# A decoder layer on eight cores: attention values turned into SBUF, their division moved to GpSimd, bias halves interleaved, and the order of work laid anew

**Profile.** One profiled execution on the slowest core, in us unless ns is written; L12 is line 12 of the kernel. 1 busy time (PEld: TensorE's weight loads), 2 busy tenths in 40 slices (PEclk: granted clock), 3 DMA queues, 4 the chain that ended last, 5 costly groups with the idle time before them and its releaser, 6 DMA issues.

```text
span 214.3 us, 7615 instructions; the slowest of 8 cores (212.8 to 214.3 us)
## 1 busy us (share of the span) xinstructions
PE 191.0 (89%) x3038; PEld 132.3 (62%) x3038; DVE 184.1 (86%) x395; ACT 148.9 (69%) x346; POOL 123.0 (57%) x195
## 2 busy tenths in 40 slices
PE   0549879999999999999999999999999999869962
PEld 0447445777766676567578667766876756435741
DVE  1496988999996998999599989979989999997893
ACT  2558998879799678689666838876794877546420
POOL 3134696299979946372825282766558547875400
PEclk9999999999999999999999999999999999987998
DMA  3889997223420000000000000000000000000001
GB/s 48 179 195 347 298 263 156 58 52 70 97 56 3 3 3 5 3 0 5 3 0 3 28 3 5 3 0 3 3 29 26 5 0 3 24 3 0 24 24 50
DMA packets 15433, 11.15 MB, mean 52 GB/s; under 512 B 6371, under 2 KB 14628, under 8 KB 15398
## 3 DMA queue, kind: packets, MB, share of 16 engines
q1 hardware_dynamic: 15398, 10.67, 19.4%
HBM read 6.99 MB, written 1.05 MB: 38 GB/s over the span
## 4 chain that ended last, share of the span: by engine, by line
PE 54%; DVE 25%; ACT 9%; issue 6%; POOL 3%; DMA 2%; SPq 1%; ACTq 0%; POOLq 0%; DVEq 0%
PE work L1861 7%; PE work L1841 4%; PE work L1712 4%; PE work L1736 4%; PE score L1826 4%; PE work L1885 3%; PE work L1865 3%; PE work L1693 3%; ACT probs L771 2%; DVE negmax_A L1296 2%; PE work L1717 2%; PE work L1871 2%; PE work L1740 2%; PE score L1807 2%; DVE negmax_B L1296 2%
## 5 line engine op out<-in xcount | busy, mean ns | idle before, releaser
L771 ACT ACTIVATE probs<-score 128x512 f32<-128x512 f32 x64 | 34.0, 603 | 4.8 <-PE score L1826 4.6
L1861 PE MATMUL work<-wgu,biasT 128*128 128x512 f16 (+1 forms) x84 | 20.1, 362 | 0.6 <-ACT biasT L719 0.5
L449 POOL TENSOR_TENSOR mlp<-mlp 128x704 f32<-128x704 f32 x7 | 11.7, 1676 | 14.9 <-ACT mlp L700 14.9
L1296 DVE TENSOR_REDUCE negmax_A<-score 128x8 bf16<-128x1024 f32 x16 | 18.9, 1215 | 0.5 <-PE score L1784 0.5
L1296 DVE TENSOR_REDUCE negmax_B<-score 128x8 bf16<-128x1024 f32 x16 | 18.8, 1213 | 0.3 <-PE score L1784 0.3
L1885 PE MATMUL work<-wd,bias_q 128*128 128x256 f16 x96 | 13.0, 289 | 2.9 <-ACT bias_q L719 2.9
L719 ACT ACTIVATE bias_q<-work 128x256 f16<-128x256 f32 (+1 forms) x16 | 7.8, 496 | 9.1 <-PE work L1871 8.9
L449 POOL TENSOR_TENSOR biasT<-biasT 128x256 f32<-128x256 f32 x7 | 5.1, 730 | 15.4 <-DVE biasT L1234 15.4
L1885 PEld LDWEIGHTS work<-wd,bias_q 128*128 128x128 f16 x96 | 9.4, 102 | 5.9 <-issue 3.5
L1861 PEld LDWEIGHTS work<-wgu,biasT 128*128 128x128 f16 x84 | 7.4, 98 | 7.3 <-issue 1.3
L452 POOL TENSOR_TENSOR mlp<-mlp 128x704 f32<-128x704 f32 x7 | 11.7, 1678 | 0.1
(11 more groups left out here) (248 smaller groups left out, 613.7 us busy)
## 6 DMA issues: line engine op xcount, KB each, us to landing
bias_rows<-biasT SPq DMA_DIRECT2D x16, 64.0 KB, 3.6
raw_qk<-raw_v_A SPq DMA_DIRECT2D x16, 64.0 KB, 2.1
out<-outt SPq DMA_DIRECT2D x8, 128.0 KB, 1.7
ctxt<-ctx SPq DMA_DIRECT2D x1, 896.0 KB, 14.4
mlp<-w_down SPq DMA_DIRECT2D x1, 704.0 KB, 9.1
mlp<-w_gate SPq DMA_DIRECT2D x1, 640.0 KB, 9.5
mlp<-w_up SPq DMA_DIRECT2D x1, 640.0 KB, 11.8
raw_qk<-wqk_a SPq DMA_DIRECT2D x1, 512.0 KB, 5.9
```

Of the source, the lines that this page charges most:

```text
L449: nc.gpsimd.tensor_tensor(y, y, c, ALU.add).then_inc(sem(f"{name}_up"), 1)
L771: nc.scalar.activation(probs[:, k % SLOTS, :], score[p], ACT.Exp).then_inc(sem("probs"), 1)
L1296: nc.vector.tensor_reduce(negmax[OF[s]][b % 2][:, 2 * pair:2 * pair + 2, 0:HB], two.rearrange("p (b h t) -> p b h t", b=2, h=HB), AX_X, AL ...
L1861: nc.tensor.matmul(out2, xqT[b % 2][:, 0, k, :], wgu[:, wx, k, :, c0:c1], start=(k + wx == 0), stop=False)
```

**Timings so far.**

| what | value |
|---|---|
| median of 3 runs | 217.39 us |
| the profiled execution's own time | 216.13 us |
| its span on the slowest core | 214.3 us |
| TensorE busy | 191.0 us (89%) |
| VectorE busy | 184.1 us (86%) |
| ScalarE busy | 148.9 us (69%) |
| GpSimd busy | 123.0 us (57%) |
| chain that ended last | PE 54%, DVE 25%, ACT 9%, issue 6%, POOL 3% |

**Reference program.**

```python
x = x + attn(layernorm(x))                       # causal, with a relative bias (stage L, A)
x = x + xattn(layernorm(x), ctx, ctx, mask)      # cross attention (stage B, C)
x = x + ffn(layernorm(x))                        # fp4-rounded x, weights and h, width 704 (stage D, E)

def attn(...):                                   # xattn alike, with the mask in place of the bias
    att = softmax(q @ k.T / sqrt(D) + rel_bias)  # per head
    y = (att @ v)                                # [heads, tokens, 16], side by side to [tokens, 256]
    return y @ W_proj + b_proj

def ffn(x):
    gate, y = fp4(x) @ fp4(w_gate).T, fp4(x) @ fp4(w_up).T
    return fp4(silu(gate) * y) @ fp4(w_down).T
```

**Patch.** The turn of the values' bank writes a new SBUF tile `turned` and frees the bank itself; the reciprocals read `turned`; the product is GpSimd's; VectorE's second turn follows as a step of its own (`turn_A`, `turn_B`) further down its list. `divide_rows` is GpSimd's; `turn_values` and `turn_rows` are VectorE's.

```diff
+        turned = {s: sb(f"turned_{s}", [P, 2 * D]) for s in "AB"}
...
+            def divide_rows(b, s):
+                pool.wait_ge(sem(f"{s}_rsum"), b + 1)
+                if b:
+                    pool.wait_ge(sem(f"{s}_att"), b)
+                if b == 0 and s == "B":
+                    pool.wait_ge(sem("w5_lo"), 1)
+                tokens = turned[s][:, :].rearrange("p (n w) -> p n w", w=32)
+                nc.gpsimd.tensor_tensor(rows[s][:, :].rearrange("p (n w) -> p n w", w=DH), tokens[:, :, 0:DH],
+                                        rsum[s][:, :].unsqueeze(2).to_broadcast([P, H, DH]), ALU.mult).then_inc(sem(f"{s}_rows"), 1)
...
-            def divide_by_sum(b, s):
+            def turn_values(b, s):
                 dve.wait_ge(sem("pv_done"), 2 * (pv_used(b, s) + 1))
                 n = work_of(b, (s, "pv"))
-                if b == 0 and s == "B":
-                    dve.wait_ge(sem("w5_lo"), 1)
-                nc.vector.transpose(work[n][:, :], work[n][:, :]).then_inc(sem(f"{s}_turned"), 1)
-                dve.wait_ge(sem(f"{s}_turned"), b + 1)
-                tokens = work[n][:, :].rearrange("p (n w) -> p n w", w=32)
+                if b:
+                    dve.wait_ge(sem(f"{s}_rows"), b)
+                nc.vector.transpose(turned[s][:, :], work[n][:, :]).then_inc(sem(f"work{n}_free"), 1)
+                dve.wait_ge(sem(f"work{n}_free"), work_used(b, (s, "pv")) + 1)
+                tokens = turned[s][:, :].rearrange("p (n w) -> p n w", w=32)
                 nc.vector.reciprocal(rsum[s][:, :], tokens[:, :, DH]).then_inc(sem(f"{s}_rsum"), 1)
-                dve.wait_ge(sem(f"{s}_rsum"), b + 1)
-                nc.vector.tensor_tensor(rows[s][:, :].rearrange("p (n w) -> p n w", w=DH), tokens[:, :, 0:DH],
-                                        rsum[s][:, :].unsqueeze(2).to_broadcast([P, H, DH]), ALU.mult).then_inc(sem(f"work{n}_free"), 1)
-                dve.wait_ge(sem(f"work{n}_free"), work_used(b, (s, "pv")) + 1)
+
+            def turn_rows(b, s):
+                dve.wait_ge(sem(f"{s}_rows"), b + 1)
                 if b >= 2:
                     dve.wait_ge(sem({"A": "A_attT_lo", "B": "C_attT_lo"}[s]), b - 1)
                 nc.vector.transpose(att[s][b % 2][:, :], rows[s][:, :]).then_inc(sem(f"{s}_att"), 1)
```

The bias of stage A is put into the score banks in two 16-bit halves x, for two pairs of banks. The pairs were opened one after the other; now the second opening does its own first half and both second halves, the first bank pair's among them:

```diff
                 if s == "A":
-                    for x in range(2):
+                    for x, which in ((0, 0),) if pair == 0 else ((0, 1), (1, 0), (1, 1)):
                         for j in QUAD:
-                            for p in (2 * pair, 2 * pair + 1):
+                            for p in (2 * which, 2 * which + 1):
```

`USES` and the lists of TensorE, VectorE, ScalarE and GpSimd are all in another order. The steps are the same but for the new ones. The ends of two lists, as an instance; TensorE's:

```diff
             D_gate_up(6, 0)
             D_gate_up(6, 1)
-            D_gate_up(6, 2)
             C_proj(7)
-            E_hT0(4)
             E_hT1(4)
+            D_gate_up(6, 2)
```

and VectorE's, where `hu_last` and `hr_last` scale and round the two parts of the last sequence's h:

```diff
             gated(7, 0)
-            store_output(4)
             gated(7, 1)
             hu_last(0)
+            gated(7, 2)
+            store_output(4)
+            store_output(5)
             E_hT1(6)
+            hu_last(1)
             E_hT0(6)
             hr_last(0)
-            gated(7, 2)
-            store_output(5)
-            hu_last(1)
-            E_hT0(7)
             hr_last(1)
             store_output(6)
+            E_hT0(7)
             E_hT1(7)
             store_output(7)
```

More of the change, by code:

```diff
@@ L559, in _ @@
             round_batch(DOWN, 2)
+            rsqrt_L(6)
             nmA(2)
-            rsqrt_C(0)
-            scale_x(0)
             round_x(0, 0)
             rsqrt_A(2)
+            round_x(0, 1)
+            rows_A(3)
+            rsqrt_C(0)
+            rows_B(1)
+            scale_x(0)
             low_C(1)
-            rsqrt_L(6)
-            round_x(0, 1)
+            round_x(0, 2)
+            rows_A(4)
             nmC(1)
-            round_x(0, 2)
+            rsqrt_C(1)
+            round_x(1, 0)
+            scale_x(1)
+            round_x(1, 1)
             low_A(3)
-            round_x(1, 0)
+            round_x(1, 2)
+            low_A(4)
             nmA(3)
             rsqrt_A(3)
[L574 to L579, removed]
             round_h(0, 0)
@@ L582, in _ @@
             round_h(0, 1)
+            rows_B(2)
             round_h(0, 2)
+            rsqrt_A(4)
             low_C(2)
-            rsqrt_A(4)
+            rsqrt_L(7)
             nmC(2)
+            rows_A(5)
+            rsqrt_C(2)
             round_x(2, 0)
+            rows_B(3)
+            scale_x(2)
             round_x(2, 1)
-            rsqrt_C(2)
-            scale_x(2)
             round_x(2, 2)
+            low_C(3)
             round_h(1, 0)
-            low_A(5)
-            low_C(3)
+            nmC(3)
             round_h(1, 1)
             round_h(1, 2)
-            nmC(3)
+            low_A(5)
             rsqrt_C(3)
+            scale_x(3)
+            round_x(3, 0)
+            round_x(3, 1)
             nmA(5)
-            round_x(3, 0)
+            round_x(3, 2)
             rsqrt_A(5)
-            scale_x(3)
-            round_x(3, 1)
+            rows_B(4)
             low_C(4)
-            round_x(3, 2)
+            rows_A(6)
+            nmC(4)
             round_h(2, 0)
-            nmC(4)
             round_h(2, 1)
-            low_A(6)
             round_x(4, 0)
             round_x(4, 1)
+            low_A(6)
+            rsqrt_C(4)
+            rows_A(7)
+            scale_x(4)
+            round_h(2, 2)
             nmA(6)
-            round_h(2, 2)
+            round_x(4, 2)
             rsqrt_A(6)
             low_A(7)
-            rsqrt_C(4)
-            scale_x(4)
             nmA(7)
-            round_x(4, 2)
+            rsqrt_A(7)
+            rows_B(5)
             round_h(3, 0)
             low_C(5)
-            rsqrt_A(7)
             round_h(3, 1)
@@ L999, in _ @@
             exps_B(1, 3)
-            take_piece(5)
             B_k(2)
             sqA(2)
-            A_ctxT(3)
-            A_attT(3)
-            B_v(2)
+            take_piece(6)
             L_v(4)
-            C_attT(1)
[L1008 to L1014, removed]
+            sqC(0)
+            take_piece(7)
+            normalise_A(2)
+            L_mT(4)
+            B_yT(2)
+            take_piece(8)
+            C_attT(1)
             exps_A(4, 0)
@@ L1018, in _ @@
             exps_A(4, 3)
-            B_yT(2)
             C_xqT(0)
+            B_q(2)
+            A_ctxT(3)
+            normalise_L(6)
             sqC(1)
-            B_q(2)
-            sqA(3)
[L1024 to L1040, removed]
+            L_v(5)
+            L_q(5)
+            centre_x(1)
+            tanh_chunk(0, 0)
+            B_mT(2)
+            tanh_chunk(0, 1)
+            A_attT(3)
+            L_xnT(6)
+            tanh_chunk(0, 2)
+            exps_B(2, 0)
+            A_attT(4)
+            exps_B(2, 1)
+            A_ctxT(4)
+            exps_B(2, 2)
+            L_k(5)
+            exps_B(2, 3)
+            C_xqT(1)
+            sqA(3)
             B_k(3)
             ah(0)
-            L_xnT(7)
-            B_q(3)
+            normalise_A(3)
+            L_q(6)
+            B_yT(3)
             L_mT(5)
-            C_xqT(1)
-            C_attT(2)
+            sqA(4)
+            tanh_chunk(1, 0)
             exps_A(5, 0)
@@ L1050, in _ @@
             exps_A(5, 2)
-            tanh_chunk(1, 0)
             exps_A(5, 3)
             tanh_chunk(1, 1)
+            B_q(3)
+            C_attT(2)
             E_hT1(0)
-            sqA(4)
+            normalise_A(4)
+            E_hT0(0)
+            centre_x(2)
+            tanh_chunk(1, 2)
+            sqC(2)
             B_v(3)
[L1057 to L1060, removed]
+            L_k(6)
             B_mT(3)
             B_yT(4)
-            sqC(2)
-            E_hT0(0)
-            tanh_chunk(1, 2)
+            normalise_L(7)
+            B_k(4)
             exps_B(3, 0)
@@ L1070, in _ @@
             B_q(4)
-            A_attT(5)
-            C_xqT(2)
-            ah(1)
-            L_q(6)
-            tanh_chunk(2, 0)
-            L_k(6)
-            C_attT(3)
-            L_q(7)
-            tanh_chunk(2, 1)
-            B_mT(4)
-            B_v(4)
-            tanh_chunk(2, 2)
-            sqC(3)
-            centre_x(3)
+            L_xnT(7)
+            L_v(6)
+            ah(1)
+            C_attT(3)
+            B_v(4)
+            L_q(7)
+            C_xqT(2)
+            B_mT(4)
+            tanh_chunk(2, 0)
+            sqC(3)
+            A_attT(5)
+            centre_x(3)
+            tanh_chunk(2, 1)
             exps_B(4, 0)
@@ L1097, in _ @@
             exps_A(6, 3)
+            A_ctxT(5)
+            L_v(7)
+            normalise_A(5)
+            A_ctxT(6)
+            E_hT1(1)
+            C_attT(4)
+            ah(2)
             B_v(5)
-            normalise_A(5)
-            C_attT(4)
-            L_v(7)
             B_k(5)
-            A_ctxT(6)
+            E_hT0(1)
+            B_k(6)
+            L_mT(7)
             B_yT(5)
-            ah(2)
-            L_mT(7)
-            C_xqT(3)
```

(195 more changed lines are left out.)

395 lines of the change are left out of this document (204 added, 191 removed), and 30 rows, old and new, of the table USES.

**After the run.** Run time went up by 1.1%.

The changed kernel takes 219.43 us, the median of 4 runs (218.69 to 220.26), against 217.12 us before beside it (216.57 to 217.58, 4 runs): a ratio of 1.0109, with a 95% interval of 1.0063 to 1.0154. It is slower by about 1.1%; 215.7 us was forecast.

The account below looks back on a forecast made before the run. TensorE was taken to set the pace through the middle, VectorE or chains between engines only before that and in the drain. Terms: -0.7 - 0.3 + 0.3 - 0.5 - 0.5 = -1.7 us, so 215.7 us, between 213.8 and 218.2.

Parts of the forecast that it names:

- What sets the pace: Whole kernel: TensorE full from 100 to 140 us; VectorE or a chain between engines decides only at 34-62 and 178-196 us.
- The product's removal from VectorE: Sixteen products, 6.8 us off VectorE, mostly into slack; of about 1.3 us at 34 to 62 us, 0.7 us gained.
- the early bank: Values' banks come free some 0.7 us sooner, saving perhaps 0.3 us of scattered waits.
- GpSimd's product at 0.62 us, and two hand-overs: Last sequence's chain: GpSimd's 0.62 us for VectorE's 0.42, plus some 0.1 for hand-overs; 0.3 us lost if GpSimd is free.
- a product stuck in GpSimd's list: Rival: products wait behind 1.68 us roundings, some 0.5 us at five sequences; gain gone, 218.2 us. Chance of slower 0.21.
- The projection of sequence 7 ahead of a gate product: Tail's order: sequence 7's projection goes ahead of a gate product, some 0.5 us gained.
- The last sequence's remainder of 0.54 us moved behind the last rounding: Tail's order: the remainder now runs while TensorE transposes the last rounding's result, 0.5 us gained.
- The interleaved bias halves: Bias matmuls in the new order: counted as nothing, as they are the same matmuls.

**Why the prediction was wrong.**

It forecast 215.7 us; the kernel takes 219.43, slower than before by 1.1% (ratio 1.0109, 1.0063 to 1.0154).

The main cause is the new order of the last steps, after the values product of the last sequence, and more by what it does to TensorE's clock than by its length. With the order of before put back there and all else as changed, the kernel took 217.45 us in place of 219.43, and the slowest core's span fell by 2.0 us (217.25 to 215.25). These two ran apart, with 216.26 and 217.12 us for the kernel before beside them; on the chip of the 217.45 us, a variant of the changed kernel that differs only in how one sequence's masks are put in took 219.34 us. The loss has three parts:

- The order's length, 0.6 us. On cores that nothing else held up, it takes 175.6 us from the first turned values to the last store, for 175.0 before and 175.0 with the old order put back.
- The clock, 2.0 us on the slowest core. The new order leaves TensorE idle 2.26 us and then 1.84 us. After the first of these the granted clock fell from 2.4 to 1.2 GHz on five of eight cores, and on three of them it was still low under the gate and up products of the last sequence. These took 26 us from the last sequence's second residual to the last store, where the others took 24.1. With both idle times filled by matmuls that nobody reads, no core's clock was below 1.00 from 192 to 200 us, and the slowest span fell by 1.25 us. It is less than 2.0, for on four cores the clock fell at 208 to 212 us. The time's ratio to before, 1.0089 (1.006 to 1.0118), doesn't set this run apart from the changed kernel; the clock and the spans do.
- Outside the spans, 0.4 us. The time of an execution less its slowest span is 2.18 us for the changed kernel and 1.79 before, and 1.75 us with the product alone put back on VectorE. So it comes with the product on GpSimd; the mechanism isn't known.

The Trainium skill, page "TensorE: Matmul & The Clock Gate", Part 1, says that the low clock is the default state and activity releases it. By that the fill had to keep the clock up, and the trace agrees from 192 to 200 us: eight of eight cores at 1.00 with it, three of eight without.

Step by step:

- **What sets the pace.** TensorE full in the middle, VectorE and chains at both ends: the first part holds. TensorE is busy 39.99 of 40 us from 100 to 140 us after the change too.
- **The product's removal from VectorE, 0.7 us gained, and the early bank, 0.3 us.** This step failed: 1.0 us was counted, and nothing of it reached the end. In the kernel with the old last steps put back, sequence 7's values are divided 0.8 us sooner than before (148.9 for 149.7 us after the first of sequence 0); the product's removal, the early bank and the new order of the middle weren't told apart. But the residual that follows comes no sooner (152.3 to 152.6 for 152.3 to 153.1 us), since its projection waits on TensorE behind the gate and up products of sequence 6. Relief of an engine that wasn't the limit moved one step and not the end. VectorE's relief was also smaller than the 6.8 us counted: its busy time fell by 5.3 us.
- **GpSimd's product at 0.62 us, and two hand-overs, 0.3 us lost on the last sequence.** Right: the 16 took 0.61 to 0.63 us each, and in the last sequence it is 1.19 us from the reciprocals to the end of the second turn, for 0.94 before. The way in which the forecast said that it might fail, a product stuck in GpSimd's list, happened in the list but not in the chain: five products started 1.6 to 4.7 us after their reciprocals, but VectorE waited for the product 1.3 us in all. What the forecast left out is the 0.4 us outside the spans.
- **The projection of sequence 7 ahead of a gate product, 0.5 us gained.** This step failed. The residual did come sooner, 2.66 us after the turned values where it takes 3.54 with the old last steps put back. But from that residual to the transposes of the last sequence's x it grew from 6.42 to 7.46 us: moving the projection ahead put two gated products, 1.55 us of VectorE, behind the residual, in the chain, where they had been ahead of it. The 0.9 us gained was spent there, and 0.15 us more.
- **The last sequence's remainder of 0.54 us moved behind the last rounding, 0.5 us gained.** This step failed too. The last rounding ends 0.35 us sooner after the transposes, but from its end to the end of the last store it takes 3.08 us for 2.33: the down product of the last sequence, which used to run during that rounding, now runs after it.
- **The clock.** The forecast had no term for it, though one of the rows read for it showed a granted clock of 0.91 in the drain of the kernel before, from 178 to 196 us. In that profile it cost nothing, as TensorE had time to spare (in 6 of 32 other runs of the kernel before the slowest core was some 1 us longer, at a low clock); in the new order the same fall meets the gate products and costs 2.0 us on the slowest core.
- **The interleaved bias halves, nothing.** They weren't run alone, so nothing is shown of them; the middle as a whole, in which they stand, ended 0.8 us sooner where no core waited for a mask.

Of the rivals: five cores waited for the mask rows in the profile, up to 1.9 us on one; with that mask put in without the late rows no core waited, and the kernel took 219.34 us, no less. Such waits are a matter of the execution: in the profile with the old last steps put back, and the same transfers, there was none.

What stays open is why the product on GpSimd adds 0.4 us between the time of an execution and its slowest span. With the old last steps put back and the clock kept up, the slowest span is 214.5 us for 214.3 before, and what is left of the loss (217.06 us for 216.07) lies outside it, another 0.4 us of it unexplained.

**What to carry to other kernels.**

Moving a step off a busy engine is worth what the next full engine in its chain lets through: follow the step to the next milestone that all orders share, and compare there. Start the comparison ahead of the first step that was moved: from the residual on, the new tail looks 1.4 us longer, and from the start of the chain it is 0.6. In a drain, count per reordered step what now stands between the two ends of the chain, on the engine that does the chain's work, rather than what is now early. And look at where the clock-sensitive products lie after idle times: with 8 cores the slowest decides, so a fall that hits three of eight costs as if it hit all.

**What the runs showed of the hardware that was not expected.**

- VectorE's product with both inputs in SBUF takes 0.42 to 0.46 us where GpSimd runs nothing or something under 0.7 us beside it, and 1.39 to 2.69 us beside GpSimd instructions of 1.4 to 3.2 us (four of the 16 on core 0); with the values in PSUM it was always 0.42 us. The Trainium skill, page "SBUF — State Buffer", section "Who interferes with whom", says that a VectorE instruction with two SBUF inputs contends with a GpSimd instruction that reads SBUF. The trace agrees: the 2.10 us product started 1.09 us into a GpSimd addition of 2.90 us and ended 0.3 us after it. So the turn into SBUF goes with the product on GpSimd; one without the other is dear: with the product alone back on VectorE the kernel took 232.29 us.
- Another VectorE step grew beside GpSimd: the one of 128x18 elements that writes `xscale` takes 0.18 us, and took 0.45 to 0.57 us in the three of eight that ran beside a GpSimd rounding of 1.68 us. Before the change it took 0.18 us seven times of eight. With the steps that write `wscale` and `maskt` it is 2.1 us more of VectorE's work, though the change has no line on them.
- The time of an execution less the span of its slowest core differs between kernels: 1.76 to 1.85 us before, 1.75 to 1.79 us with the product put back on VectorE, 2.16 to 2.20 us for the changed kernel, and 2.28 to 2.98 us with eight matmuls added to the old last steps. Its cause wasn't found.
- The clock's fall is a matter of core and run. In one profile of the changed kernel it met the last gate products on three cores of eight; on two it came sooner after the residual, where it cost nothing, and on three not at all. The idle time ahead of it was 2.24 to 2.26 us on all eight.
